# Both attention loops written out in full, one gamma product moved to ScalarE, and a new order of work in the first attention

## What was changed

Three things. (1) `steps` no longer makes a loop: all steps are emitted one after the other, with constant semaphore values. It serves both attentions. (2) In the token stage, of the five gamma products of a VectorE group the first (the patch itself) is done by ScalarE, one column of 128 at a time, three groups ahead of that engine's correction. (3) In the first attention the maxima of the pair's second image are turned at the start of the next step, behind the projections; the means run five pairs ahead (they ran four) and stand late in the step; the variance comes ahead of the planes; the bucket comparison comes before the values; ScalarE copies the values after the factor; VectorE normalises before the second product; the SyncE queue follows.

```diff
         def scaled(g, pool):
-            return sum(SRC for k in range(g) if on_pool(k) == pool)
+            return sum(SRC if pool else SRC - 1 for k in range(g) if on_pool(k) == pool)
...
             for s, (x, j) in enumerate(((pat[i % NPT], j0), (low, j0), (low, j0 + 1), (top, j0), (top, j0 + 1))):
+                if s == 0 and not on_pool(g):
+                    continue
...
-                for g in range(NG):
+                act.wait_ge(sem("gam"), 16)
+                for k in range(NG + EV):
+                    if k < NG and not on_pool(k):
+                        inputs(act, k)
+                        i, j0, m = where(k)
+                        for j in range(j0, j0 + m):
+                            t = i * GRID + j
+                            last = nc.scalar.activation(xg[k % NX][:, 0, (j - j0) * IMG:(j - j0 + 1) * IMG],
+                                                        pat[i % NPT][:, j, :], ACT.Copy, scale=gam_sb[:, 0, t:t + 1])
+                        last.then_inc(sem("by_act"), 1)
+                    if k < EV:
+                        continue
+                    g = k - EV
...
-    with eng.Fori(0, count) as it:
-        for k in range(Step.UNROLL):
-            step(Step(it * Step.UNROLL + (loop0 + k), loop0 + k, it))
+    for i in range(loop0, loop0 + count * Step.UNROLL):
+        step(Step(i, i, 0))
...
-        LEAD, LAG, LOOP0 = 4, 3, 6
+        LEAD, LAG, LOOP0 = 5, 3, 6
...  TensorE, one step
                     if s.has(2):
                         project(s)
-                    if s.has(4):
-                        mean(s)
+                    if s.has(0):
+                        maxima(s, 0, 1)
                     if s.has(1):
                         scores(s, 0)
                     if s.has(-1):
                         weighted(s, -1, 1)
+                    if s.has(4):
+                        variance(s)
                     if s.has(2):
                         planes(s)
                     if s.has(1):
+                        buckets(s, 1, 1)
                         values(s)
-                        buckets(s, 1, 1)
-                    if s.has(4):
-                        variance(s)
-                    if s.has(1):
-                        maxima(s, 0)
+                        maxima(s, 1, 0)
                         scores(s, 1)
                     if s.has(0):
                         weighted(s, 0, 0)
+                    if s.has(5):
+                        mean(s)
                     if s.has(-2):
                         numerators(s)
                     if s.has(2):
                         buckets(s, 2, 0)
-                    if s.has(1):
-                        maxima(s, 1)
...  ScalarE, one step
+                    if s.has(4):
+                        v_row(s)
                     if s.has(1):
-                        v_copy(s)
                         same(s, 1, 1)
                     if s.has(0):
                         exponentials(s, 0, 0, 1)
-                    if s.has(4):
-                        v_row(s)
+                    if s.has(1):
+                        v_copy(s)
                     if s.has(0):
+                        exponentials(s, 0, 1, 0)
                         outputs(s, 0, 0)
-                        exponentials(s, 0, 1, 0)
...  VectorE, one step
-                    if s.has(4):
-                        center(s)
+                    if s.has(0):
+                        max_rows(s, 0, 1)
                     if s.has(1):
                         products(s, 0)
                         row_max(s, 0)
                     if s.has(2):
                         signs(s)
                     if s.has(1):
-                        max_rows(s, 0)
-                        products(s, 1)
-                        row_max(s, 1)
+                        max_rows(s, 1, 0)
                     if s.has(3):
                         normal(s)
                     if s.has(4):
                         guess(s)
+                    if s.has(1):
+                        products(s, 1)
+                        row_max(s, 1)
                     if s.has(-1):
                         reciprocals(s)
+                    if s.has(5):
+                        center(s)
                     if s.has(-2):
                         divide(s)
-                    if s.has(1):
-                        max_rows(s, 1)
```

More of the change, by code:

```diff
@@ L169, in tokens, with inputs @@
             return ap[:, :, i * GRID + j0:i * GRID + j0 + m]
-        def scale(eng, ops, g, made):
+        def inputs(eng, g):
             i, j0, m = where(g)
@@ L179, in scale @@
             after(eng, sem("done"), g - NX + 1)
+        def scale(eng, ops, g, made):
+            inputs(eng, g)
+            i, j0, m = where(g)
             top, low = blk[i % NBL], blk[(i + 1) % NBL]
@@ L194, in load @@
                     after(sp, sem("by_dve"), scaled(last, False))
+                    hold(sp, sem("pass"))
+                    after(sp, sem("by_act"), scaled(last, False) // (SRC - 1))
                     sp.dma_start(blk[(i + 1) % NBL][:], xblk[:, i + 1]).then_inc(sem(f"row{i % NPT}"), 16)
@@ L212, in group @@
                     after(pe, sem("evac"), g - NB + 1)
-                    before = scaled(g, on_pool(g))
+                    before = scaled(g, on_pool(g)) - (0 if on_pool(g) else 1)
                     acc = pst[g % NB][:, 0:m * IMG]
                     for s in range(SRC):
-                        pe.wait_ge(sem("by_pool" if on_pool(g) else "by_dve"), before + s + 1)
+                        if s == 0 and not on_pool(g):
+                            pe.wait_ge(sem("by_act"), scaled(g, False) // (SRC - 1) + 1)
+                        else:
+                            pe.wait_ge(sem("by_pool" if on_pool(g) else "by_dve"), before + s + 1)
                         last = nc.tensor.matmul(acc, w_sb[:, s, :], xg[g % NX][:, s, 0:m * IMG], start=s == 0,
@@ L499, in keys_max, with store_max @@
                                          [64, 4 * T])).then_inc(sem(f"nmb{im}"), 16)
-                def store_max(s, im):
-                    p = s.i + 1
+                def store_max(s, d, im):
+                    p = s.i + d
                     sp.wait_ge(sem("nmT"), 2 * p + (im + 1))
@@ L509, in step @@
                     i = s.i
[L510 to L515, removed]
+                    if s.has(0):
+                        store_max(s, 0, 1)
                     if s.has(-2):
@@ L524, in step @@
                                     sem(f"rbc{p}"), 16)
+                    if s.has(3):
+                        p = s.mod(3, 2)
+                        sp.wait_ge(sem("rs"), (i + 4) * NEWTON_OPS)
+                        hold(sp, sem("pass"))
+                        after(sp, sem(f"rsb{p}"), 16 * s.half(3))
+                        sp.dma_start(std_dram[p, 0:N2].rearrange("(r c) -> r c", c=VC), rstd[:]).then_inc(sem("std_st"), 16)
                     if s.has(0):
@@ L540, in step @@
                                      osb[p][D:128:32].rearrange("j g t -> j (g t)")).then_inc(sem("den_st"), 16)
-                    if s.has(1):
-                        store_max(s, 0)
+                    if s.has(4):
+                        sp.wait_ge(sem("vrow"), i + 5)
+                        hold(sp, sem("pass"))
+                        after(sp, sem("vread"), i + 4)
+                        sp.dma_start(vc[:], vrow[:]).then_inc(sem("vc"), 16)
                     if s.has(-1):
@@ L548, in step @@
                         sp.dma_start(den[:], den_dram[p].rearrange("(r c) -> r c", c=26)).then_inc(sem("den"), 16)
-                    if s.has(4):
[L550 to L553, removed]
                     if s.has(1):
+                        store_max(s, 1, 0)
                         keys_max(s, 1, 0)
@@ L561, in step @@
                         sp.dma_start(rec_dram[p].rearrange("(r c) -> r c", c=26), rec[:]).then_inc(sem("rec_st"), 16)
-                    if s.has(1):
-                        store_max(s, 1)
                 steps(sp, LEAD, LAG, LOOP0, step)
@@ L611, in weighted, with maxima @@
                     last.then_inc(sem("pv"), 1)
-                def maxima(s, im):
-                    p = s.i + 1
+                def maxima(s, d, im):
+                    p = s.i + d
                     pe.wait_ge(sem("max"), 2 * p + (im + 1))
                     after(pe, sem("nmT"), 2 * p + im)
-                    after(pe, sem("osb"), 2 * s.i + im)
+                    after(pe, sem("osb"), 2 * s.i - im)
                     for x in range(2):
@@ L635, in mean @@
                 def mean(s):
-                    after(pe, sem("vrow"), s.i + 4)
-                    until(pe, sem("ve"), s.i + 1, PAIRS)
-                    mm(g2[:, 0:N2], mean_w[:], h_of(s.i + 4), start=True, stop=True).then_inc(sem("mean"), 1)
+                    after(pe, sem("vrow"), s.i + 5)
+                    until(pe, sem("ve"), s.i + 2, PAIRS)
```

(13 more changed lines are left out.)

## The computation

```python
# tokens: image and four shifted copies, normalised per image, times gamma, 8x8 patches through a matrix
normed = (concat - mean) * rsqrt(var + EPS) * gamma + beta
h = conv(normed, W, stride=8) + b                       # [128, 169, 128]
# first attention: hashed buckets scale the scores, 8 heads of 16
x = layernorm(h); q = x @ Wq + bq; v = x @ Wv + bv
bkt = bucket(sign(q_aug @ hyperplanes))
scores = q @ q.T / sqrt(128)                            # keys are the queries
att = softmax(scores * (30 + (bkt_i == bkt_j)))
h = h + att @ v
# then a second attention and eight experts (ffn), the best expert per token
h = h + ffn(layernorm(h))
```

## Where the time went without the edit

| what | value |
|---|---|
| time, median of 3 runs | 3388.64 us (3376.48 to 3394.75) |
| the profiled execution's own time | 3369.88 us |
| its span | 3367.7 us |
| TensorE busy | 2759.2 us (82%) |
| VectorE busy | 2055.3 us (61%) |
| GpSimd busy | 1699.6 us (50%) |
| ScalarE busy | 1589.2 us (47%) |
| granted TensorE clock, mean | 0.924 |

### Profiler output for the unedited kernel

How to read it: one execution, slowest core, us unless ns; L and a number is a source line. 1 busy time by engine, 2 the same in 40 slices (tenths; PEclk the granted TensorE clock), 3 DMA queues, 4 the chain that set the end, 5 groups by cost and what they waited for, 6 DMA issues and landing times. The chain is left out here.

```text
span 3367.7 us, 97686 instructions
## 1 busy us (share of the span) xinstructions
PE 2759.2 (82%) x33498; PEld 1808.2 (54%) x33499; DVE 2055.3 (61%) x3997; ACT 1589.2 (47%) x2515; POOL 1699.6 (50%) x2918
## 2 busy tenths in 40 slices
PE   4995787787787777773899999999999996488887
PEld 2442444444444444442566666666666664477776
DVE  8995767676666667672455555555555554355554
ACT  3332655565555555561455444544544552244443
POOL 4873666666666666662234444444444446333333
PEclk8997989898889889895899999999999997799999
DMA  5220444444444444452012222121212223455654
GB/s 242 107 84 26 141 136 134 137 138 128 131 139 135 125 139 136 131 143 60 23 49 64 61 59 66 59 61 58 66 58 61 65 65 97 125 178 180 179 177 146
DMA packets 227226, 362.58 MB, mean 108 GB/s; under 512 B 66480, under 2 KB 132144, under 8 KB 225712
## 3 DMA queue, kind: packets, MB, share of 16 engines
q1 hardware_dynamic: 210480, 308.29, 30.9%
q0 software_dynamic: 15232, 37.98, 3.1%
q10 hardware_dynamic: 1152, 11.08, 0.8%
HBM read 299.40 MB, written 46.57 MB: 103 GB/s over the span
## 5 line engine op out<-in xcount | busy, mean ns | idle before, releaser
L892 POOL TENSOR_TENSOR lsh_scr<-lsh_scr,lsh_nmb 128x507 f32<-128x507 f32 x512 | 586.7, 1178 | 278.4 <-DMA lsh_nmb<-maxima 269.4
L1409 DVE TENSOR_REDUCE att_nmx<-att_s 128x6 f32<-128x1014 f32 x256 | 311.4, 1217 | 338.6 <-PE att_s L1146 338.1
L792 DVE SCALAR_TENSOR_TENSOR lsh_scr<-lsh_fac,lsh_s 128x2028 f32<-128x2028 bf16 x128 | 290.2, 2267 | 182.6 <-PE lsh_s L580 182.6
L1315 ACT ACTIVATE att_prob<-att_s 128x1014 f32<-128x1014 f32 x256 | 260.0, 1016 | 207.3 <-PE att_s L1146 205.5
L1584 POOL DMA_INDIRECT t_sorted<-att_rows,att_dest x192 | 191.9, 999 | 276.4 <-DVE att_dest L1512 233.7
L711 ACT ACTIVATE lsh_scr<-lsh_scr 128x1014 f32<-128x1014 f32 x256 | 267.1, 1043 | 122.3 <-POOL lsh_scr L892 121.9
L1741 POOL DMA_INDIRECT out<-moe_ys,moe_ids x176 | 169.9, 965 | 298.2 <-DVE moe_ys L1841 297.5
L800 DVE TENSOR_REDUCE lsh_nm<-lsh_scr 128x12 f32<-128x2028 f32 x128 | 290.2, 2268 | 9.1
L727 ACT ACTIVATE lsh_fac<-lsh_s,lsh_col 128x2028 bf16<-128x2028 f32 x128 | 248.9, 1944 | 6.7 <-PE lsh_s L580 4.9
L1141 PE MATMUL att_s<-att_kp,att_qp 32*128 32x169 f32 x2048 | 224.2, 338 | 26.8 <-issue 20.9
L217 PE MATMUL tok_pst<-tok_xg,tok_w 128*128 128x384 f32 (+1 forms) x520 | 202.6, 534 | 51.7 <-DMA tok_w<-in_wtok 29.1
(11 more groups left out here) (259 smaller groups left out, 6595.0 us busy)
## 6 DMA issues: line engine op xcount, KB each, us to landing
lsh_nmb<-maxima SPq DMA_DIRECT2D x128, 676.0 KB, 4.7
moe_w<-in_w SPq DMA_DIRECT2D x176, 256.0 KB, 3.0
lsh_nmb<-maxima SPq DMA_DIRECT2D x256, 169.0 KB, 5.0
moe_xs<-t_sorted SPq DMA_DIRECT2D x176, 129.0 KB
att_rb<-reciprocals SPq DMA_DIRECT2D x64, 338.0 KB
tok_blk<-in_xblk SPq DMA_DIRECT2D x14, 896.0 KB, 5.7
hT<-in_ximg ACTq DMA_DIRECT2D x8, 1352.0 KB, 12.2
tok_pat<-in_xpatch SPq DMA_DIRECT2D x13, 832.0 KB, 7.3
```

Of the source, the lines that this page charges most:

```text
L792: nc.vector.scalar_tensor_tensor(scr[s.mod(1, 2)][im][:], fac[:], 30.0, ps_s[:, :, 0:3 * T], ALU.add, ALU.mult).then_inc(sem("stt"), 1)
L892: nc.gpsimd.tensor_tensor(v, v, nmb[im][:, :, j, :], ALU.add).then_inc(sem("sub"), 1)
L1315: fn(prob[im][:, j:j + 2, :], ps_s[:, j:j + 2, 0:3 * T], ACT.Exp, scale=scale).then_inc(sem("exp"), 1)
L1409: nc.vector.tensor_reduce(nmx[im][:, :, 32 * j + D:32 * j + D + 33:32].rearrange("p x j -> p j x"), ps_s[:, j:j + 2, 0:3 * T].rearrange("p ...
```

## Expected

Each stage had its own limit: VectorE in the token stage, engine order in the first attention, TensorE in the second. Savings 20 + 170 + 41 = 231 us off 3388.64 us gave about 3160 us, range 3095 to 3240 us.

## Measured

The kernel now needs 4.3% more time.

The changed kernel takes 3527.8 us (median of 4 runs, 3520.61 to 3536.13) against 3382.56 us before (4 runs): ratio 1.043, 95% interval 1.0379 to 1.048. It is slower by 145 us. Its profiled execution took 3520.61 us, with a span of 3518.8 us.

What follows compares the result with a forecast made beforehand.

Steps and rivals of the forecast that it cites:

- The step that failed: First attention, second half of the step: normalising earlier, mean and some copies off the path before the scores; 2 us per step.
- the gap in front of the scores: First attention: factor ready at 922.1 us, scores start only at 924.9 us, because projections and a mean stand ahead.
- The strongest way to the other side: First attention: maxima turned a step later reach GpSimd late, 5 us more per step, about 3420 us; slower 0.03.
- 20 us to the product taken over by ScalarE: Token stage: 33 VectorE groups lose one product; ScalarE's products queue with corrections waiting for GpSimd, so 20 us saved.
- Up to 29 us: Token stage: upper limit of the saving, 33 groups each losing one VectorE product of about 0.89 us.
- 41 us to writing out: Second attention, TensorE nearly full: written-out steps do 1448 matmuls per 100 us, the loop 1380; 4.7% of some 880 us.
- about 1 us per step, 54 us: First attention: writing out removes nine gaps at loop turns, where TensorE stands idle 4.95 us; about 1 us per step.
- the 10 us for steps outside the loop: First attention: some 10 us saved in steps outside the loop, added to 160 us for the 54 loop steps.
- 18.9: First attention: average loop step in us before the change, from 54 steps between 443.2 and 1464.2 us; expected about 15.9.

## Looking back

### Why the prediction was wrong

**The main cause.** VectorE takes its instructions in their order: in the changed kernel it stood idle up to 910.73 us for the rows of one operation although the scores of a product further back in its queue lay ready from 909.41 us. The change put the normalising and four small operations on 26x13 elements (the first guess of the deviations) between the first image's row maxima and the second image's product, which is on the path that sets the step: TensorE's next comparison and ScalarE's next factor wait for that product. There they come too early for their data and at the worst moment. VectorE waits some 2.2 us per step for the rows of deviations that return over DRAM (140.5 us in 63 waits). When it goes on, GpSimd has just started to add the rows of maxima, which came through the same queue, and beside these additions three operations of 0.16 us take 1.1 us each. The product starts 5.75 us after its scores (915.16 against 909.41 us); in the kernel before it was 0.2 us (916.25 against 916.05 us). With both moved behind that product and all other new orders kept, the kernel took 3287.2 us and not 3527.8: 241 us come back. TensorE's waits for VectorE's products, ahead of its comparisons, came to 275.6 us in the changed kernel and to 3.9 us with the two moved. With all orders of the first attention put back it took 3270.9 us. The rows of those waits, in this order (total us, times, longest):

```profile
PE lsh_s L598 <- DVE lsh_scr L812: 275.6, 65, 5.8
PE lsh_s L598 <- DVE lsh_scr L812: 3.9, 5, 1.8
```

**How it divides.** With the order untouched and only two tiles of the small operations placed in PSUM, the kernel took 3368.6 us: GpSimd's slowing of these operations alone is worth 159 us of the 241. The rest is the normalising, that is, the wait for its rows and its own slowing (a median of 0.65 us before, 1.18 us after); it gives back only 46 us when it is moved alone (3481.4 us in one run), because a wait for the variances, hidden until then, takes its place. With only the queue of loads reordered, so that the rows of deviations go ahead of the maxima, the kernel took 3436.5 us, 91 us less: the normalising then waits no more, but the small operations wait for the variances and still meet GpSimd.

**The step that failed.** "The new order normalises earlier and takes the mean and some copies off this path: I estimate 2 us per step." The prediction counted this as a gain, 108 us in 54 steps. I looked at the gap in front of the scores that normalising might close, and put at nothing what the operations cost in front of the second product: I did not ask when their rows arrive and what GpSimd does at that time. Measured, the new orders cost 251.9 us in the first attention (1508.5 us with them, 1256.6 us with the orders of before in the same written-out loops).

**Nor did the gap close.** Before, the scores began 2.8 us after their factor was ready (922.1 to 924.9 us). In the changed kernel it is 2.6 us (920.34 to 922.95 us): the projection no longer waits for the normalising, but its second half waits for VectorE's division (1.10 us), and the turned maxima now stand between it and the scores. With normalising and small operations moved behind the product it is 3.0 us, the projection waiting 1.8 us for the normalising, and all the other new orders together still cost 19.5 us. So the gain that I had estimated was not there in either place.

**The strongest way to the other side was another one.** I named maxima that reach GpSimd too late, over DRAM, at 5 us per step. In the changed kernel GpSimd does wait longer for them (568.7 us in the stage against 269.4), but with VectorE's two items moved and the maxima still turned a step later it waits 290.0 us, and the kernel is at 3287.2 us: GpSimd's longer idle time follows from the longer step. The time that this rival gave, 3420 us, was the nearer one, but not by its mechanism.

**What held.** In the token stage I gave 20 us to the product taken over by ScalarE; the first attention's first centring came 16.9 us earlier. Up to 29 us was worked out, but the step down to 20 us from no measurement, so that it came out so near is in part luck. In the second attention I gave 41 us to writing out; it became 45.5 us shorter. TensorE's idle time there that nothing in the profile ends, ahead of its scores, fell from 20.9 to 0.3 us. The rest is about what its busy time lost: 1038 us for 15169 matmuls at a granted clock of 0.98 (1640 to 2720 us) became 1013 us for 15135 at 1.00 (1840 to 2870 us). For writing out the first attention I gave about 1 us per step, 54 us; with the orders of before it was 38.5 us. TensorE's gaps between the nine turns, added up over the stage of the kernel before, come close to that figure (total us, times, longest):

```profile
PE lsh_g L630 <- issue: 37.9, 8, 5.6
```

These three gains add up to 101 us, and the new orders take all of it and more. Two smaller things in the sum: the 10 us for steps outside the loop came from no measurement, and from the first to the last of 54 executions there are 53 steps, so a loop step was 19.3 us and not 18.9; neither changes the outcome.

**The clock followed.** TensorE's granted clock in the stretch from 500 to 1300 us was 0.91 before, 0.80 after, 0.93 with the orders put back, 0.87 with both items behind the product and 0.84 with the two tiles in PSUM. After the idle 4.95 us of a step the first projection took 1.50 us for two matmuls; the mean, of the same shape, took 0.84 us late in a busy stretch. The clock read in windows of 2 us was 1.00 up to 915 us and 0.50 (the lower of its two levels, 1.2 and 2.4 GHz) from 917 to 925 us, behind that idle time. The gaps thus cost twice, and they come first: the clock is higher in every kernel in which the product starts earlier. How much of the 241 us is the clock's no run separates. In the kernel before, too, slow work was no mark of a turn of the loop: the projection at 921.6 us took 1.50 us without a gap right ahead of it.

Beside additions of about 1.2 us each (4.82 us for four), three operations of 0.16 us took 1.1 us; the reciprocal, the centring and the division kept their 0.31, 0.45 and 0.49 us under the same additions, and an operand in PSUM brought the three back to 0.15 to 0.17 us. The Trainium skill, in "SBUF — State Buffer", section "Who interferes with whom", says that VectorE and GpSimd share one pair of ports, that an operation of VectorE with two inputs in SBUF contends with one of GpSimd that reads SBUF, that `tensor_scalar` can contend too, in a two-port mode, where whichever issues first holds the pair for its whole instruction and the other is blocked, and that an operation with at most one SBUF input outside those modes does not contend. The traces agree with this; in which mode the small operations ran no trace shows.

At the turns of the loop in the first attention of the kernel before TensorE stood idle for 4.0 to 5.6 us, and written out these gaps are gone. The Trainium skill, in "Runtime: NRT & Kernel Launch", section "Instruction fetch mechanics", says that a taken branch to code outside the window held breaks the sequential prefetch of instructions, forces a fetch before execution goes on, and is one reason to write loops out. The traces agree as far as they go: writing out removes the branch and the loop's register work together, and no run separates them.

### What to carry to other kernels

An operation that is short in the trace is short at that moment: before moving one in an in-order queue, look at when its data land and at what the other engines, GpSimd here, do at the new place. Moving two cheap items ahead of the one product that the other engines wait for cost 241 us here. Put work that needs data from DRAM behind the work on the critical path, and where a small operation must run beside GpSimd, try an operand in PSUM: here it kept such operations at 0.15 to 0.17 us.

### What the runs showed of the hardware that was not expected

- The slowing did not grow with the size of the operation: 13 elements per partition took 1.1 us beside GpSimd, about as long as one of GpSimd's additions, and three in a row took three times that (911.81 to 915.16 us); the normalising, with 338 elements per partition, took 1.16 us.
- Operations beside the same additions were untouched when an operand lay in PSUM, and so was the reciprocal from SBUF to SBUF (0.31 us).
- Putting two tiles of 13 columns into PSUM, with nothing else moved in the order, was worth 159 us in a kernel of 3528 us.
